# A gated cross-attention layer with experts: the 589 keys cut into five blocks of 118 instead of 128, 128, 128, 128 and 77

**Profiler page.** The page is one execution under the profiler, slowest core; times in us unless marked ns, Lnnn a source line. Parts: engine busy times, 40 slices in busy tenths (PEclk is TensorE's granted clock), DMA queues, the critical chain, the costliest instruction groups (busy, mean ns, idle before and its releaser), DMA issues.

```text
span 246.3 us, 6603 instructions
## 1 busy us (share of the span) xinstructions
PE 231.8 (94%) x2212; PEld 152.9 (62%) x2212; DVE 216.9 (88%) x504; ACT 162.5 (66%) x305; POOL 93.3 (38%) x120
## 2 busy tenths in 40 slices
PE   7999999999999999999989899879999999999992
PEld 2845344656777677767757577637757566656562
DVE  2589999999999999999999988982989998878786
ACT  2489799476977777887847776554675655665651
POOL 6500000430444432344429433098665931131310
PEclk9799999999999999999999999999999999999998
DMA  6980000075566676666595559743000000100001
GB/s 225 422 368 3 1 1 0 3 170 128 130 141 145 139 170 140 141 145 134 132 170 128 132 114 144 159 100 85 4 0 3 0 0 0 45 0 0 0 1 43
DMA packets 71546, 23.81 MB, mean 97 GB/s; under 512 B 67758, under 2 KB 71015, under 8 KB 71399
## 3 DMA queue, kind: packets, MB, share of 16 engines
q1 hardware_dynamic: 71328, 23.47, 39.2%
q10 hardware_dynamic: 199, 0.09, 0.1%
HBM read 6.26 MB, written 0.52 MB: 28 GB/s over the span
## 4 chain that ended last, share of the span: by engine, by line
DVE 47%; PE 24%; issue 18%; ACT 6%; POOL 2%; DVEq 2%; ACTq 0%; POOLq 0%
DVE halves L680 15%; DVE w_att L665 11%; DVE x_tok L846 6%; DVE v_lo L823 5%; ACT g_hi L535 4%; PE ps_s L909 3%; PE ps_s L911 2%; PE ps_s L910 2%; PE ps_t L916 2%; POOL halves L299 2%; DVE w_s L688 2%; PE ps_o L909 2%; PE ps_t L909 2%; PE ps_t L911 2%; PE ps_t L910 2%
## 5 line engine op out<-in xcount | busy, mean ns | idle before, releaser
L299 POOL TENSOR_SCALAR halves<-w_att,scaled 128x640 f16<-128x640 f32 x48 | 45.0, 954 | 101.2 <-DVE scaled L674 101.2
L437 ACT ACTIVATE w_att<-w_att,shift 128x589 f32<-128x589 f32 (+1 forms) x64 | 49.9, 781 | 31.4 <-DVE w_att L665 31.3
L680 DVE SCALAR_TENSOR_TENSOR halves<-w_att,scaled,halves 128x640 f16<-128x640 f32 x64 | 58.6, 936 | 1.2 <-POOL halves L299 1.2
L665 DVE TENSOR_SCALAR_CACHE_REDUCE w_att<-ps_s 128x589 f32<-128x589 f32 (+1 forms) x64 | 48.3, 765 | 2.7 <-PE ps_s L911 2.7
L909 PE MATMUL ps_o<-pt,v_hi 128*128 128x128 f16 x256 | 47.6, 220 | 3.0 <-DMA pt<-halves 3.0
L910 PE MATMUL ps_o<-pt,v_hi 128*128 128x128 f16 x256 | 47.3, 219 | 0.0
L911 PE MATMUL ps_o<-pt,v_lo 128*128 128x128 f16 x256 | 47.3, 219 | 0.0
L909 PE MATMUL ps_s<-kv_hi,g_hi 128*128 (+2 forms) x128 | 37.0, 290 | 0.8 <-DVE w_att L665 0.8
L910 PE MATMUL ps_s<-kv_lo,g_hi 128*128 (+2 forms) x128 | 36.9, 289 | 0.0
L530 ACT ACTIVATE v_hi<-ps_s 128x512 f32<-128x512 f32 x36 | 21.5, 598 | 21.9 <-PE ps_s L911 21.8
L911 PE MATMUL ps_s<-kv_hi,g_lo 128*128 (+2 forms) x128 | 31.1, 289 | 0.0
(11 more groups left out here) (168 smaller groups left out, 492.3 us busy)
## 6 DMA issues: line engine op xcount, KB each, us to landing
w_s<-in_w_ffn SPq DMA_DIRECT2D x1, 3456.0 KB, 15.5
pt<-halves SPq DMA_TRANSPOSE x64, 2.8
x_tok<-in_x SPq DMA_DIRECT2D x2, 256.0 KB, 5.1
w_att<-in_wk_t SPq DMA_DIRECT2D x1, 512.0 KB, 5.0
w_att<-in_wq_t SPq DMA_DIRECT2D x1, 512.0 KB, 5.9
w_att<-in_wv_t SPq DMA_DIRECT2D x1, 512.0 KB, 7.0
pt<-in_L_xattn_Wo SPq DMA_DIRECT2D x1, 512.0 KB, 7.9
out<-x_tok SPq DMA_DIRECT2D x1, 256.0 KB, 2.3
```

Of the source, the lines that this page charges most:

```text
L299: pool.tensor_scalar(halves[:, p, t, :, 0, :], probs[:, p, t, :, :], scaled[:, p * QT + t:p * QT + t + 1], 1.0, ALU.mult, ALU.mult).then_i ...
L437: act.activation(e, e, ACT.Exp, scale=-1.0, bias=shift[:, c], accum_out=denom[:, c]).then_inc(exp_done, 1)
L665: dve.tensor_scalar(w_att[:, bass.ds((p * QT + t) * PADDED, KEYS)], ps_s[bank][:, 0:KEYS], -EXP_SCALE, None, ALU.mult, ALU.min, accum_out= ...
L680: dve.scalar_tensor_tensor(halves[:, p, t, :, 1, :], probs[:, p, t, :, :], scaled[:, p * QT + t:p * QT + t + 1], halves[:, p, t, :, 0, :], ...
```

**Starting point.**

| what | before |
|---|---|
| median of 3 runs | 248.11 us (245.98 to 248.23) |
| profiled execution, its own time | 248.11 us |
| its span | 246.3 us |
| busy share TensorE, VectorE | 94%, 88% |
| busy share ScalarE, GpSimd | 66%, 38% |
| attention turns | about 47 to 165 us of the span |
| DMA transposes `pt<-halves` | 64, median 2.8 us from issue to landing |

**Task.**

```python
def xattn(x, latents, ...):                # x: ctx_1024; latents: normalised x; batch 2, 8 heads of 128
    xn = _layernorm(x, gamma_media, beta_media)        # 77 context tokens
    ln = _layernorm(latents, gamma_lat, beta_lat)      # 512 latent tokens
    q = ln @ Wq + bq
    kv = jnp.concatenate([xn, ln], axis=1) @ Wkv + bkv # 589 keys
    k, v = jnp.split(kv, 2, axis=-1)
    q, k, v = (to_heads(q), to_heads(k), to_heads(v))
    sim = jnp.einsum('bhid,bhjd->bhij', q * DH ** (-0.5), k)
    attn = jax.nn.softmax(sim, axis=-1)
    out = jnp.einsum('bhij,bhjd->bhid', attn, v)
    return out.transpose(0, 2, 1, 3).reshape(b, -1, INNER) @ Wo + bo

x = x + tanh(g_xattn[0]) * xattn(ctx_1024, _layernorm(x), ...)
x = x + tanh(g_ffn[0]) * ffn(_layernorm(x), ...)   # a shared branch and the best 2 of 8 experts, SwiGLU 128-256-128
```

**Patch.** A block of keys has 118 columns instead of 128, so that five of them hold 590, one more than the keys. The probabilities of a tile lie 590 columns apart instead of 640, and `high` and `low` work on 590 columns; they write 118 of the 128 columns that each block keeps in `halves`, and the other 10 are set to zero once, on GpSimd. The DMA turns four blocks of 128 as before. TensorE turns the 117 keys of the fifth block instead of 77, and the weighted sums contract over 118 rows instead of 128, and over 117 instead of 77 for the fifth block. The value rows are cut the same way.

```diff
--- before.py
+++ after.py
@@ -22,7 +22,9 @@
 TILES = BATCH * QT
 KEYS = SEQ + CTX
 KT = QT + 1
-PADDED = KT * P
+KB = 118
+REST = KEYS - QT * KB
+PADDED = KT * KB
 HI_POOL, HI_ACT = (0, 1, 2), [3]
 
 UNITS = BATCH * HEADS
@@ -141,7 +143,7 @@
 
         halves = sb("halves", [P, 2, QT, KT, 2, P], F16)
         pt = sb("pt", [P, 2, 2 * QT, SEQ], F16)
-        pt_c = sb("pt_c", [CTX, 2, 2, SEQ], F16)
+        pt_c = sb("pt_c", [REST, 2, 2, SEQ], F16)
         ident_h = sb("ident_h", [P, P], F16)
         wo = pt[:, 1, :, :].rearrange("p k q -> p (k q)")[:, 0:2 * INNER].bitcast(F32).rearrange("p (h o) -> p h o", o=P)
 
@@ -264,6 +266,7 @@
             pool.affine_select(out=ident[:, :], in_=ident[:, :], compare_op=ALU.not_equal, fill=1.0, base=0,
                                pattern=[[-1, P]], channel_multiplier=1).then_inc(pool_step, 1)
             pool.wait_ge(pool_step, 3)
+            pool.memset(halves[:, :, :, :, :, KB:].rearrange("q p t k a c -> q (p t k a) c"), 0.0)
             pool.tensor_copy(ident_h[:, :], ident[:, :]).then_inc(consts, 1)
 
             steps = [3]
@@ -296,7 +299,7 @@
                 if u > 1:
                     pool.wait_ge(landed[p][t], u // 2 * 16)
                     pool.wait_ge(ctx_turned, u - 1)
-                pool.tensor_scalar(halves[:, p, t, :, 0, :], probs[:, p, t, :, :], scaled[:, p * QT + t:p * QT + t + 1], 1.0,
+                pool.tensor_scalar(halves[:, p, t, :, 0, 0:KB], probs[:, p, t, :, :], scaled[:, p * QT + t:p * QT + t + 1], 1.0,
                                    ALU.mult, ALU.mult).then_inc(hi_pool, 1)
 
             def ln_factors(b):
@@ -441,14 +444,14 @@
                 if not isinstance(u, int) or u > 1:
                     act.wait_ge(landed[p][t], pair_of(u) * 16)
                     act.wait_ge(ctx_turned, u - 1)
-                act.activation(halves[:, p, t, :, 0, :], probs[:, p, t, :, :], ACT.Copy,
+                act.activation(halves[:, p, t, :, 0, 0:KB], probs[:, p, t, :, :], ACT.Copy,
                                scale=scaled[:, p * QT + t:p * QT + t + 1]).then_inc(hi_act, 1)
 
             def keep_context(u, p):
 
                 act.wait_ge(ctx_turned, u + 1)
                 act.wait_ge(weighed, u * QT)
-                act.activation(pt_c[:, p, :, :].rearrange("k a q -> k (a q)"), ps_t[0][0:CTX, :].bitcast(F16),
+                act.activation(pt_c[:, p, :, :].rearrange("k a q -> k (a q)"), ps_t[0][0:REST, :].bitcast(F16),
                                ACT.Copy).then_inc(ctx_kept, 1)
 
             def weights_high(c):
@@ -496,12 +499,12 @@
                 for s in range(2):
                     for c in range(PREP):
                         values_high(b * (2 * QT) + (QUERY_JOBS + s * PREP + c),
-                                    b * (KT * INNER) + ((s * PREP + c) // 2 * INNER + c % 2 * SEQ), P, c)
+                                    b * (KT * INNER) + ((s * PREP + c) // 2 * INNER + c % 2 * SEQ), KB, c)
                         if (s, c) in ((0, 2), (1, 2)):
                             exponentials(0, b * 2 + s, 0)
             for n in range(MEDIA_JOBS):
                 at = (n // 2 * KT + QT) * INNER + n % 2 * SEQ
-                values_high(QUERY_JOBS + TOKEN_JOBS + n, at, CTX, n)
+                values_high(QUERY_JOBS + TOKEN_JOBS + n, at, REST, n)
             for t in range(QT):
                 exponentials(1, t, 1)
                 if t == 1:
@@ -677,8 +680,8 @@
 
                 done, order = (hi_pool, HI_POOL) if t in HI_POOL else (hi_act, HI_ACT)
                 dve.wait_ge(done, u * len(order) + order.index(t) + 1)
-                dve.scalar_tensor_tensor(halves[:, p, t, :, 1, :], probs[:, p, t, :, :], scaled[:, p * QT + t:p * QT + t + 1],
-                                         halves[:, p, t, :, 0, :], ALU.mult, ALU.subtract).then_inc(lo_done, 1)
+                dve.scalar_tensor_tensor(halves[:, p, t, :, 1, 0:KB], probs[:, p, t, :, :], scaled[:, p * QT + t:p * QT + t + 1],
+                                         halves[:, p, t, :, 0, 0:KB], ALU.mult, ALU.subtract).then_inc(lo_done, 1)
 
             def weights_low(c):
 
@@ -717,10 +720,10 @@
                     row_maximum(0, t, 0, s)
                     for c in range(PREP):
                         values_low(b * (2 * QT) + (QUERY_JOBS + s * PREP + c),
-                                   b * (KT * INNER) + ((s * PREP + c) // 2 * INNER + c % 2 * SEQ), P, c)
+                                   b * (KT * INNER) + ((s * PREP + c) // 2 * INNER + c % 2 * SEQ), KB, c)
             for n in range(MEDIA_JOBS):
                 at = (n // 2 * KT + QT) * INNER + n % 2 * SEQ
-                values_low(QUERY_JOBS + TOKEN_JOBS + n, at, CTX, n)
+                values_low(QUERY_JOBS + TOKEN_JOBS + n, at, REST, n)
 
             row_recip(0, 0)
             for t in range(QT):
@@ -1010,7 +1013,7 @@
                 for t in range(QT):
                     for a in range(2):
                         at = a * SEQ + t * P
-                        last = pe.transpose(dst[0:CTX, at:at + P], halves[:, p, t, QT, a, 0:CTX], ident_h[:, :])
+                        last = pe.transpose(dst[0:REST, at:at + P], halves[:, p, t, QT, a, 0:REST], ident_h[:, :])
                 last.then_inc(ctx_turned, 1)
 
             def weigh(u, p, t):
@@ -1030,10 +1033,10 @@
                     v = bass.ds(v_at, P)
                     if t < QT:
                         q = slice(t * P, (t + 1) * P)
-                        last = split_product(ps_o[:, bass.ds(dst_at, P)], (v_hi[:, v], v_lo[:, v]),
-                                             (pt[:, p, 2 * k, q], pt[:, p, 2 * k + 1, q]), start=False, stop=False)
+                        last = split_product(ps_o[:, bass.ds(dst_at, P)], (v_hi[0:KB, v], v_lo[0:KB, v]),
+                                             (pt[0:KB, p, 2 * k, q], pt[0:KB, p, 2 * k + 1, q]), start=False, stop=False)
                     else:
-                        last = split_product(ps_o[:, bass.ds(dst_at, SEQ)], (v_hi[0:CTX, v], v_lo[0:CTX, v]),
+                        last = split_product(ps_o[:, bass.ds(dst_at, SEQ)], (v_hi[0:REST, v], v_lo[0:REST, v]),
                                              (pt_c[:, p, 0, :], pt_c[:, p, 1, :]), start=False, stop=False)
                 return last
 
@@ -1061,9 +1064,9 @@
                 for s in range(2):
                     scores(0, b * 2 + s, s, False)
                     for c in range(PREP):
-                        values(b * (2 * QT) + (QUERY_JOBS + s * PREP + c), b * KEYS + (s * PREP + c) // 2 * P, P, c % 2, c)
+                        values(b * (2 * QT) + (QUERY_JOBS + s * PREP + c), b * KEYS + (s * PREP + c) // 2 * KB, KB, c % 2, c)
             for n in range(MEDIA_JOBS):
-                values(QUERY_JOBS + TOKEN_JOBS + n, n // 2 * KEYS + SEQ, CTX, n % 2, n)
+                values(QUERY_JOBS + TOKEN_JOBS + n, n // 2 * KEYS + QT * KB, REST, n % 2, n)
             for t in range(QT):
                 scores(1, t, t % 2, True)
                 if t == 1:
```

**Predicted.** It took VectorE (busy 19.90 of 20 us) and TensorE (19.96) as close limits in the attention turns. 248.1 less 2.0 for VectorE's relief plus 0.2 for wider context loads gave 246.3 us, range 243.8 to 249.2.

**After the run.** The kernel now needs 2.3% more time.

The kernel went from 248.17 us (median of 4 runs, 245.98 to 248.46) to 252.81 us (4 runs, 252.31 to 255.88). The ratio is 1.0232, with a 95% interval of 1.0132 to 1.0333: slower by 2.3%. The interval lies wholly above 1, but it leaves open whether the loss is more than 2%. The profiled execution took 252.55 us, with a span of 250.8 us.

A forecast was written before the change was run, and what follows sets the result against it.

The forecast's parts named there:

- The step that failed: Attention turns, loop beside VectorE's: with equal DMA bytes it loses one low half's 52 ns a turn, 0.8 us over 16.
- the loop through the DMA: Attention turns: first low half ends at 70.86 us, its DMA transpose follows, TensorE starts on that tile at 73.94.
- The prediction's way to a slower kernel: TensorE's context-transpose loads show in full: 61 to 93 ns each, 4.1 us over 16 turns, 251.4 us; slower by over 1%: 0.13.
- the term for them in the sum: TensorE's eight context-transpose weight loads, 77 to 117 columns, overlap; 0.2 us added over the kernel.
- VectorE's relief: VectorE's low halves lose 50 of 640 columns: 52 ns each, 3.3 us over 64 tiles, or 73 ns, 4.7 us.
- net gain of 1.8 us: Whole kernel: 2.0 us saved, taken between 0.8 and 3.3, against 0.2 us added, from 248.1 to 246.3 us.
- The zeroing at the start: New zeroing at the kernel's start: should hide behind the loads, with no time added to the sum.

**Why the prediction was wrong.**

The main cause of the slower time is the start address of `halves`, the tile that the DMA transposes read. The change shortens `w_att` by 1600 bytes in each partition and so moves `halves` from a multiple of 256 bytes to 192 bytes past one. The median transpose then takes 3.3 us to land instead of 2.8 us. With 64 bytes of padding that put it back, the changed kernel took 245.59 us against 248.26 us for the kernel before; with only `halves` shifted by 192 bytes, the kernel before took 255.35 us, and with only `pt`, the tile that they write, shifted so, 248.43 us.

Point by point:

- **The step that failed: "the DMA moves as many bytes as before, so this loop loses one low half's 52 ns a turn".** The prediction had found the loop through the DMA (first low half, transpose, weighted sum of that tile) and had read its length from the timeline. But it took the transfer's time from its bytes. The bytes were equal and the time was not: the queue's engine time went from 1545 to 1782 us. From the end of the first low half to TensorE's start on that tile it was 3.08 us in a turn of the kernel before (70.86 to 73.94 us) and 3.64 us in a turn of the kernel after (84.96 to 88.60 us). So the loop got longer where it was to get shorter by 52 ns, it overtook VectorE's own work, and a steady turn grew from 7.27 to 7.73 us.
- **Where the loss lies.** The profiled executions took 248.11 and 252.55 us. The 13 turns between the first and the last start of a reciprocal took 96.83 us before and 99.91 us after, 3.1 us more: nine of them grew by 0.44 to 0.47 us, the other four became shorter. From there to the end of the attention (ScalarE's copy to `kv_f`, at 171.40 and 175.86 us) it took 29.09 and 32.36 us, 3.3 us more. In the kernel before with both tiles shifted by 192 bytes that stretch took 30.51 us, and with only `halves` shifted 30.14 us, so the address accounts for 1.1 to 1.4 us of it; the rest coincides with a low granted clock in the changed kernel (0.63 and 0.52 of 2.4 GHz between 154 and 158 us). Against this, the stretch ahead of the first turn took 1.9 us less, as the kernel before had its low clock there (0.86 at 10 to 20 us, against 1.00). Behind the attention both took 74.9 us.
- **The prediction's way to a slower kernel was not the one taken.** It had the eight loads of the context transposes, grown from 77 to 117 columns, cost 0.25 us a turn, which would give 251.4 us. They went from 0.49 to 0.52 us, so 0.03 us a turn, and the term for them in the sum, 0.2 us over the kernel, should have been at most about 0.5 us. That 251.4 us came near the measured 252.81 us is luck: it has nothing to do with the cause. The loads in the timeline after:

```profile
74.21 0.52 PEld L1016 LDWEIGHTS ps_t<-ident_h,halves 128*117 128x117 f16 x8
```

- **VectorE's relief was right.** A low half was to lose 52 to 73 ns of 936. It lost 73 ns (the mean of all 64 went from 936 to 863 ns), and 78 ns with the padding (858 ns). The upper figure was the right one; the sum was built on the lower.
- **The gain was bounded, but by TensorE.** The prediction expected a net gain of 1.8 us: for VectorE's relief it took 2.0 us, a choice between 0.8 and 3.3 us, because the loop through the DMA would lose only one low half's 52 ns a turn. With the address put back, the median is 2.7 us below that of the kernel before, and a turn went from 7.27 to 7.15 us, more than those 52 ns. VectorE at 19.64 us of 20 was no longer full, TensorE at 19.96 us was, and between 70 and 110 us the chain of waits ran over TensorE with no DMA in it. The prediction had noted that TensorE was as busy as VectorE, but its sum had no term for it.
- **The zeroing at the start stayed hidden.** GpSimd's new memset took 0.77 us, the one of `w_att` became 0.33 us shorter, and behind them GpSimd still waited 0.22 us for VectorE's first moments.

The two parts nearly add up: five blocks of 118 gave -2.7 us (245.59 against 248.26), the address +7.1 us (255.35 against 248.26), together +4.4 us, and the change measured +4.6 us. On the changed kernel the same address cost 7.2 us (252.81 against 245.59). That the parts add up is not a matter of course: with the shifted address the first low half, which is then on the chain of waits, took 1.18 us at 128 columns a block against 0.87 and 0.81 us at 118.

The Trainium skill, page "DMA: Bandwidth & Descriptors", section "How a descriptor splits into AXI transactions", says that a transaction must start at a multiple of 256 bytes, so that a descriptor which starts elsewhere begins at the boundary below and fetches bytes that are not used. The runs agree in direction: a source 192 bytes past a multiple of 256 made the landing 3.3 us instead of 2.8 us. By that section's counting a row of 256 bytes at this offset would need 14 beats of 32 bytes instead of 8, an estimate from the page, 1.75 times as many; measured, with only `halves` shifted, the landing grew 1.18 times and the queue's engine time 1.18 times (1545 to 0.449 x 16 x 253.7 = 1823 us). Without the first 20 us, which hold the loads and about 261 us of engine time in both kernels, it is about 1.22 times, an estimate from the shares in the profile. The measurement decides. No run counted transactions, so that mechanism is the page's; the dependence on the source's address is what the runs show.

**What to carry to other kernels.**

A change of a tile's size is also a change of the address of every tile allocated behind it: compare the start addresses in the two built programs before costing anything, and put what a DMA transpose reads back on a multiple of 256 bytes, with padding if need be. 192 bytes past one is the only other offset that was tried, and it is no multiple of 128 either, so these runs do not show that 256, and not 128, is the size that counts. Equal bytes and equal packets are no proof of equal transfer time; queue share and time to landing are. And where a loop through a DMA is nearly as long as the busiest engine's work in a turn, as here, a longer transfer is paid in every steady turn (0.46 us of 7.27), while relief of the busy engine ends at the next limit, here TensorE.

**What the runs showed of the hardware that was not expected.**

- Transposes in SBUF that read rows of 256 bytes: 2.8 us to landing with the source on a multiple of 256 bytes, 3.3 us with it 192 bytes past one, for 256 KB each. The same shift of the destination alone left it at 2.8 us. Other offsets were not tried.
- Weight loads: 128x117 takes 133 ns, 128x77 117 ns, both longer than the 98 to 99 ns of 118x128. Eight in a row take 0.52 and 0.49 us, 65 and 61 ns for each, so little of it shows.
- TensorE's granted clock fell once after a pause: in the changed kernel it was idle for half the time between 150 and 152 us (0.98 us busy of 2) and was then granted 0.63 and 0.52 of 2.4 GHz in the two stretches of 2 us between 154 and 158 us, the latter close to the lower level of 1.2 GHz. The kernel before had its low stretch elsewhere: 0.83, 0.50 and 0.81 between 8 and 14 us, after TensorE had been busy for 1.49 us of the 2 between 6 and 8 us; the changed kernel, with the same 1.49 us there, kept 1.00. The kernel before with both tiles shifted took 255.04 us, and its span had a mean clock of 0.991, as high as the 0.99 of the kernel before, so this is not the main cause.
